# A token loop with ten x buffers and with projections, evictions and score tiles one or two steps later

### What is the reference?

```python
def _L0_attn_ref(x, Q, K, VO):
    xq = jnp.einsum('btd,rd->btr', x, Q)          # rank 64
    xk = jnp.einsum('bue,re->bur', x, K)
    scores = jnp.einsum('btr,bur->btu', xq, xk) / sqrt(dim)
    attn = jax.nn.softmax(scores, axis=2)
    return jnp.einsum('btu,bue->bte', attn, x @ VO)
def _L0_ffn_ref(x, weight):
    w_scale = jnp.mean(jnp.abs(weight)) + EPS
    w_quant = clip(round(weight / w_scale), -1, 1)
    a_scale = jnp.max(jnp.abs(x), axis=-1, keepdims=True) + EPS
    a_quant = round(clip(x / a_scale * 127.0, -128.0, 127.0))
    return jnp.einsum('bsi,oi->bso', a_quant, w_quant) * (w_scale * a_scale / 127.0)
x = x + _L0_attn_ref(_layernorm(x, axis=-1), Q, K, VO)       # x: 4 x 4096 x 1024 float32
x = x + _L0_ffn_ref(_layernorm(x, axis=-1), weight)
```

### What does the change do?

There are ten x buffers where there were eight (the two new ones are `hx`, which is used only later), and the weight tiles are loaded into them in another order. On TensorE the projection of a group stands behind the transposes of one token more, and early score tiles come two steps later. On ScalarE the eviction of a transposed token comes one step later and that of a projection two steps later. On VectorE the maxima follow their score tiles by seven steps, and the shift of a pair comes one token earlier, behind the maxima of its step.

```diff
@@ -17,6 +17,7 @@
 NQ = 16
 NG = 8
 NB = 4
+NX = 10
 MAGIC = 12582912.0
 
 
@@ -31,7 +32,7 @@
 S1_END = {}
 for s, (t, j) in enumerate(S1_ALL):
     S1_END[t // 4] = s + 1
-S1_LAG = 6
+S1_LAG = 7
 
 
 def s1_bank_free(s):
@@ -42,7 +43,7 @@
 
 S1_STEPS = [[] for _ in range(NT + 1)]
 for s, (t, j) in enumerate(S1_EARLY):
-    S1_STEPS[min(4 * j + 5 + t, NT)].append(s)
+    S1_STEPS[min(4 * j + 7 + t, NT)].append(s)
 
 
 def kq_evicted(g):
@@ -140,14 +141,14 @@
 
 
         PT1f = PT[1][:].bitcast(F32)
-        xs = [PT1f[:, 1024 * p:1024 * (p + 1)] for p in range(8)]
+        xs = [PT1f[:, 1024 * p:1024 * (p + 1)] for p in range(8)] + [hx[0][:], hx[1][:]]
         xnT = [PT[0][:, 8192 + 4096 * p:8192 + 4096 * (p + 1)] for p in range(2)]
 
         pb = [es.enter_context(nc.psum_tensor(f"pb{k}", [128, 512], F32)) for k in range(8)]
         pbh = [p[:].bitcast(BF16) for p in pb]
 
         d_kq, d_vo = sem("d_kq"), sem("d_vo")
-        d_x = [sem(f"d_x{p}") for p in range(8)]
+        d_x = [sem(f"d_x{p}") for p in range(NX)]
         d_w = [sem(f"d_w{j}") for j in range(DC)]
         d_r = [sem(f"d_r{p}") for p in range(2)]
         d_o = [sem(f"d_o{p}") for p in range(2)]
@@ -169,11 +170,11 @@
         @block.sync
         def _(e):
             for i in range(NT):
-                if i >= 8:
-                    e.wait_ge((a_xn, g_xn)[i % 2], (i - 8) // 2 + 1)
-                e.dma_start(out=xs[i % 8], in_=xb[128 * i:128 * (i + 1), :]).then_inc(d_x[i % 8], 16)
-            for j in range(DC):
-                e.wait_ge((a_xn, g_xn)[j % 2], (NT - DC + j) // 2 + 1)
+                if i >= NX:
+                    e.wait_ge((a_xn, g_xn)[i % 2], (i - NX) // 2 + 1)
+                e.dma_start(out=xs[i % NX], in_=xb[128 * i:128 * (i + 1), :]).then_inc(d_x[i % NX], 16)
+            for j in (2, 3, 4, 5, 6, 7, 0, 1):
+                e.wait_ge((a_xn, g_xn)[j % 2], ((NT - 1 - j) // NX * NX + j) // 2 + 1)
                 e.dma_start(out=xs[j], in_=wt[128 * j:128 * (j + 1), :]).then_inc(d_w[j], 16)
 
             def load(t):
@@ -207,9 +208,9 @@
             e.wait_ge(g_init, 7)
             e.memset(xqT[64:66, :], 0.0).then_inc(g_init, 1)
             for i in range(1, NT, 2):
-                e.wait_ge(d_x[i % 8], 16 * (i // 8 + 1))
+                e.wait_ge(d_x[i % NX], 16 * (i // NX + 1))
                 e.wait_ge(a_rstd, i // 2 + 1)
-                e.tensor_scalar(out=xn[:, 1024 * i:1024 * (i + 1)], in0=xs[i % 8], scalar1=mv[:, 2 * i:2 * i + 1],
+                e.tensor_scalar(out=xn[:, 1024 * i:1024 * (i + 1)], in0=xs[i % NX], scalar1=mv[:, 2 * i:2 * i + 1],
                                 scalar2=rstd[:, i:i + 1], op0=OP.subtract, op1=OP.mult).then_inc(g_xn, 1)
             e.dma_start(out=VOc[:].rearrange("p (c f) -> p c f", f=1024),
                         in_=vo.rearrange("(c p) f -> p c f", p=128)).then_inc(d_vo, 16)
@@ -235,7 +236,7 @@
 
             def half_stats(i, eh):
                 p = 12 * (i % 2) + 6 * eh
-                own(e.bn_stats(out=st6[:, p:p + 6], in_=xs[i % 8][:, 512 * eh:512 * eh + 512]))
+                own(e.bn_stats(out=st6[:, p:p + 6], in_=xs[i % NX][:, 512 * eh:512 * eh + 512]))
                 return done[0]
 
             def aggregate(i, after):
@@ -272,18 +273,18 @@
 
             both = 0
             for i in range(NT):
-                e.wait_ge(d_x[i % 8], 16 * (i // 8 + 1))
+                e.wait_ge(d_x[i % NX], 16 * (i // NX + 1))
                 if i >= 2:
                     e.wait_ge(v_mv, i - 1)
                 half_stats(i, 0)
                 if i:
                     aggregate(i - 1, both)
                 both = half_stats(i, 1)
-                if i >= 3 and i % 2 == 1:
-                    shift((i - 3) // 2)
                 if i >= S1_LAG:
                     for s in S1_STEPS[i - S1_LAG]:
                         s1_max(s)
+                if i >= 2 and i % 2 == 0:
+                    shift((i - 2) // 2)
             aggregate(NT - 1, both)
             shift(NT // 2 - 1)
             for now in S1_STEPS[NT - S1_LAG:]:
@@ -410,7 +411,7 @@
 
             def normalise(i):
                 e.wait_ge(v_nmr, i // 2 + 1)
-                e.activation(out=xn[:, 1024 * i:1024 * (i + 1)], in_=xs[i % 8], func=AF.Identity,
+                e.activation(out=xn[:, 1024 * i:1024 * (i + 1)], in_=xs[i % NX], func=AF.Identity,
                              bias=nmr[:, i:i + 1], scale=rstd[:, i:i + 1]).then_inc(a_xn, 1)
 
             def evict_xT(i):
@@ -435,10 +436,11 @@
                     rstd_of(i // 2 + 1)
                 if i % 2 == 0:
                     normalise(i)
-                if i >= 1:
-                    evict_xT(i - 1)
-                if i >= 5 and i % 4 == 1:
+                if i >= 2:
+                    evict_xT(i - 2)
+                if i >= 7 and i % 4 == 3:
                     evict_kq(i // 4 - 1)
+            evict_xT(NT - 2)
             evict_xT(NT - 1)
             evict_kq(NG - 1)
 
@@ -637,7 +639,7 @@
             e.wait_ge(d_kq, 16)
             for i in range(NT):
                 xpose(i)
-                if i >= 4 and i % 4 == 0:
+                if i >= 5 and i % 4 == 1:
                     project(i // 4 - 1)
                 for s in S1_STEPS[i]:
                     s1(s)
```

### What does the profiler show before the change?

One profiled execution on the slowest core, in us unless ns is written; L12 is line 12 of the kernel. 1 busy time (PEld: TensorE's weight loads), 2 busy tenths in 40 slices (PEclk: granted clock), 3 DMA queues, 4 the chain that ended last, 5 costly groups with the idle time before them and its releaser, 6 DMA issues.

```text
span 560.9 us, 7803 instructions; the slowest of 8 cores (557.8 to 560.9 us)
## 1 busy us (share of the span) xinstructions
PE 474.8 (85%) x2418; PEld 221.9 (40%) x2418; DVE 271.6 (48%) x508; ACT 193.8 (35%) x325; POOL 85.5 (15%) x46
## 2 busy tenths in 40 slices
PE   0376667599999999999999999999999999866435
PEld 0333433234344444444445444444544444423112
DVE  3667873458687744251432415325153253265442
ACT  1667776356735651313332132332201101101110
POOL 5965776000066000000000000000000000000000
PEclk9966667779999999999999999999999999898578
DMA  8864466950000000002101020110201201220121
GB/s 205 262 206 171 153 222 216 195 119 0 1 2 1 1 1 1 1 1 76 63 13 76 1 75 39 39 75 1 75 39 39 75 39 39 75 75 39 37 75 75
DMA packets 11590, 40.60 MB, mean 72 GB/s; under 512 B 1184, under 2 KB 1184, under 8 KB 11552
## 3 DMA queue, kind: packets, MB, share of 16 engines
q1 hardware_dynamic: 10368, 37.75, 20.0%
q0 software_dynamic: 1184, 2.36, 2.9%
HBM read 34.08 MB, written 8.39 MB: 76 GB/s over the span
## 4 chain that ended last, share of the span: by engine, by line
PE 78%; ACT 6%; issue 5%; DMA 5%; DVE 3%; SPq 0%; DVEq 0%; ACTq 0%
PE pb L567 40%; PE pb L631 11%; PE pb L610 9%; PE pb L559 5%; PE pb L531 5%; PE pb L540 4%; DMA PT<-xb 3%; ACT xn L413 2%; PE pb L522 2%; ACT PT L421 2%; PE pb L581 1%; PE pb L620 1%; DMA hx<-xb 1%; DMA y<-hx 1%; ACT aqT L482 1%
## 5 line engine op out<-in xcount | busy, mean ns | idle before, releaser
L567 PE MATMUL pb<-PT,xn 128*128 128x512 bf16 x1024 | 252.7, 380 | 1.7 <-DVE xqT L271 0.9
L567 PEld LDWEIGHTS pb<-PT,xn 128*128 128x128 bf16 x1024 | 99.5, 98 | 121.8 <-issue 10.6
L452 ACT ACTIVATE PT<-pb 128x512 bf16<-128x512 f32 x128 | 74.3, 598 | 141.9 <-PE pb L559 141.9
L255 DVE TENSOR_REDUCE pmax<-pb 128x1 f32<-128x512 f32 x128 | 86.1, 690 | 45.9 <-PE pb L540 45.7
L323 DVE SCALAR_TENSOR_TENSOR hx<-pb,rinv,hx 128x512 f32<-128x512 f32 x32 | 22.5, 746 | 130.1 <-PE pb L610 117.7
L631 PE MATMUL pb<-wq,aqT 128*128 128x512 bf16 x256 | 64.1, 408 | 23.8 <-ACT aqT L482 23.8
L212 POOL TENSOR_SCALAR xn<-PT,mv,rstd 128x1024 bf16<-128x1024 f32 x16 | 60.3, 3776 | 27.0 <-ACT rstd L409 27.0
L522 PE MATMUL pb<-ident,xn 128*128 128x128 bf16 x256 | 27.0, 272 | 40.9 <-ACT xn L413 40.8
L610 PE MATMUL pb<-VOc,OT 128*128 128x512 bf16 x256 | 59.0, 385 | 0.0
L540 PE MATMUL pb<-xkT,xqT 66*128 66x512 bf16 x128 | 51.9, 409 | 3.6 <-ACT xqT L428 2.9
L459 ACT CAST OT<-pb 128x512 bf16<-128x512 f32 x32 | 18.7, 586 | 104.1 <-PE pb L567 104.1
(11 more groups left out here) (60 smaller groups left out, 249.7 us busy)
## 6 DMA issues: line engine op xcount, KB each, us to landing
PT<-xb SPq DMA_DIRECT2D x32, 512.0 KB, 5.6
hx<-xb SPq DMA_DIRECT2D x16, 512.0 KB, 3.3
y<-hx SPq DMA_DIRECT2D x16, 512.0 KB, 2.8
PT<-wt SPq DMA_DIRECT2D x8, 512.0 KB, 5.6
VOc<-vo POOLq DMA_DIRECT2D x1, 2048.0 KB, 24.7
KQT<-kq POOLq DMA_DIRECT2D x1, 256.0 KB, 9.4
```

Source lines behind the costliest of these rows:

```text
L255: e.reduce_max(out=pmax[:, NG * t + j:NG * t + j + 1], in_=pb[S1_BANK[s]][:], axis=AX).then_inc(v_s1, 1)
L452: e.activation(out=PT[n % 2][:, 512 * kb:512 * kb + 512], in_=pb[2 + kb % 2][:], func=AF.Exp).then_inc(a_exp, 1)
L567: last = e.matmul(pb[c % 2][:], xn[:, 1024 * kb + 128 * c:1024 * kb + 128 * c + 128], PT[n % 2][:, 512 * kb:512 * kb + 512], start=(kb == ...
```

### How fast was the old version?

| | before |
|---|---|
| time, median of 3 runs | 562.5 us (561.49 to 562.84) |
| profiled execution | 562.43 us |
| its span, slowest core | 560.9 us |
| busy PE, DVE, ACT, POOL | 85%, 48%, 35%, 15% of the span |
| PE busy, 42 to 56 us | 9.71 of 14 us, granted clock 0.69 |
| PE busy, 126 to 140 us | 14.00 of 14 us, granted clock 1.00 |

### What happened to the run time?

Faster: a run takes 2.9% less time than it did.

The changed kernel takes 546.4 us (544.88 to 546.58, 4 runs) where the kernel before takes 562.7 us (561.49 to 563.04, 4 runs). The ratio is 0.971, with a 95% interval of 0.970 to 0.9725: 16.3 us less.

The account below looks back on a forecast made before the run. The prediction took a ring of waits, with no engine full, to pace the token loop. 7 steps x 1 us plus 1 to 2 us from buffers and shift gave 562.5 - 8.5 = 554 us, range 549 to 560.

Parts of the forecast that it names:

- which wait goes: Token loop: ScalarE's 19.5 us in 8 waits for projections goes, except some 3.4 us for the last projection.
- about half of 16 us would come back: Token loop: about 16 us of waits can go, not all comes back; the forecast sum takes off 8.5 us.
- the step of 9.5 to 9.8 us: Token loop: expected step between projection starts after the change, where the mean was 10.66 us.
- TensorE's work per group at 8.5 to 9.5 us: Token loop: TensorE, like ScalarE, was put between 8.5 and 9.5 us of work per four tokens.
- The way that was seen to the other side: Later transpose evictions, fuller engines on shared memory and piled-up score tiles lose 3 us: 565 us; chance of slower 0.06.
- The other half of it: Token loop: transposes of token i wait for the eviction of i-2 behind normalisation i, helping to give the gain back.
- the order was put at 1 us a step: Token loop: gain per step against the mean of 10.66 us, counted as 7 steps x 1 us.
- VectorE's 9.5 us per four tokens as a floor of the step: Token loop: VectorE needs 8.0 us per four tokens, with its small operations some 9.5.
- 1 to 2 us from the buffers and the earlier shift: Token loop: two more x buffers and the earlier shift were to bring 1 to 2 us beside the shorter steps.
- the beginning and the tail: First projection stays at about 27 us; seven score tiles behind the last projection, formerly five, hide or cost under 1 us.

### Why the prediction had the direction right and the size wrong

The main cause of the 16.3 us: in the old order ScalarE evicted a projection as soon as TensorE had begun it and stood still 2.0 to 2.5 us in each group of four tokens but the last, and 3.8 us there, 19.5 us in sum. In the new order it does other work in that time (7.2 us in sum are left). TensorE in turn gets its work closer together: at the same low clock it is busy 7.28 of 9.79 us in a step, where it was busy 7.57 of 11.35. It is then granted 0.88 of its clock on average between 40 and 80 us, where it was granted 0.65. A step of four tokens, 11.4 us on the mean before, took 9.79 us where the clock was still low, and 7.5 to 9.0 us where it had risen.

Both parts were shown apart. Matmuls of no use (nobody reads their result), put into TensorE's waits, held the clock at 1.00 from 28 to 84 us: with them the old order took 549.35 us and the new order 541.9 us. So the order alone is worth 7.4 us at the full clock (8.3 us by the two ratios to the kernel before). At the low clock a step is 1.6 us shorter on the mean, which makes an estimate of 7 x 1.6 = 11 us; the clock's part in the 16.3 us is then 5 to 9 us by estimate. No run holds the clock low throughout in the new order, the low-clock steps of the old order lie between 10.92 and 11.86 us, and the old order got more matmuls of no use than the new one, so the split is not sharper than that.

- **Right: which wait goes.** The forecast named ScalarE's 19.5 us of waiting for projections, on the path that sets the end, and said that about half of 16 us would come back. The wait did not go as far as was said: 7.2 us in 6 waits are left, where only the last projection was to be waited for, some 3.4 us; with the clock held at 1.00 it is 2.4 us in 2 waits. All of the gain came in the token loop: the first score matmul behind it started 17.2 us earlier.
- **Wrong: the step of 9.5 to 9.8 us, since the clock was taken as fixed.** This is the step of the forecast that failed: the seven steps between projections took 8.3 us on the mean (10.7 before). The forecast put TensorE's work per group at 8.5 to 9.5 us, from durations at a clock of about 0.7. At a clock of 0.65 the changed kernel has a step like the one forecast, 9.79 us. But TensorE with its work closer together was granted more, and was then busy only 6.0 to 6.3 us in the like steps: eight transposes took 0.61 us for 1.01, a projection 1.89 us for 3.4 to 3.6, and the step fell to 8.49 us, or 7.51 us without queries. By the estimate above (5 to 9 us) this missing term made the larger part of the 7.6 us by which the forecast was too high. The way that was seen to the other side, fuller engines that slow each other on the shared memory, did not show: GpSimd's normalisation took 3780 ns for 3776, VectorE's statistics 664 for 663. The other half of it, transposes that wait for ScalarE's eviction of the token two before, did come (13.3 us in 7 waits), without giving the gain back.
- **Wrong: the step was compared with the wrong one.** 9.5 to 9.8 us is a step with query evictions. It was set against the mean of all old steps, 10.66 us, in which the last one is only 8 us long; the like steps were 10.92 to 11.86 us, 11.4 on the mean. So the order was put at 1 us a step, and it measures 1.6 at the low clock.
- **Wrong: VectorE's 9.5 us per four tokens as a floor of the step.** With the clock held at 1.00 the step is 8.13 us. In the step from 48.62 to 56.76 us of that run VectorE starts a whole group's work (8 statistics, 4 aggregates, 4 maxima and 2 shifts) and is busy 7.75 us. Adding up the durations gives too much, because the records overlap: a statistics operation of 0.69 us starts at 49.48, and the next operation already at 50.09. What holds the step at 8.13 us is ScalarE: between 32 and 80 us it is idle 0.2 us in sum. VectorE and GpSimd are close beside it: VectorE waits in that step for ScalarE's rstd, and GpSimd, though busy throughout, needs 2 x 3.78 = 7.6 us for a group.
- **Wrong in part: 1 to 2 us from the buffers and the earlier shift.** Alone, in the old order, they bring nothing (562.67 us). In the new order, where tokens are used up faster, going back to eight buffers costs about 2 us (548.4 us), and VectorE's waits for x tiles grow from 1.0 to 6.3 us in the execution traced. What the earlier shift is worth in the new order was not tested.
- **Right: the beginning and the tail.** The first projection starts at 27.83 us (27.49 before). From the start of the last projection to the matmuls that spread the row maxima it took 8.22 us before (102.31 to 110.53) and takes 7.47 us now (85.84 to 93.31), although seven score tiles stand behind that projection and not five. That is the clock: the last projection takes 1.89 us for 3.34. With matmuls of no use, where it takes 1.89 us in both orders, the tail is 6.91 us in the old order and 7.47 in the new one, so the longer tail costs 0.6 us, as forecast (under 1 us).

The late eviction of the projection does not make the gain by itself. With it, but with the projection and the transposes' evictions at their old steps, the kernel took 557.0 us: ScalarE then waited 13.8 us for the transposes that TensorE runs behind the projection (3.9 before). Whether the later projection or the later evictions of transposes make up the rest is open, and so is what the later score tiles and maxima and the other order of the weight loads do alone.

### What carries over to other kernels?

In this kernel an engine that evicted a long result as soon as it had been begun made two engines take turns. Where a trace shows such a wait, put that eviction, and those of whatever stands behind the long work in the producer's queue, as many steps later as the producer needs, and look again for the wait, as it may only have moved. When a change brings TensorE's work closer together in a stretch where the granted clock is low, do not cost its work at the old durations: give the sum at both levels of the clock. What the clock costs is quickly seen by filling TensorE's waits with matmuls of no use (12.9 us here with the old order, 4.5 us, 546.4 to 541.9, with the new one).

### What did the runs show of the hardware that the prediction had not counted on?

Matmuls without any use shortened the kernel in both orders. In the old order TensorE was busy 35.66 of 50 us between 40 and 90 us and was granted 0.65; with the useless matmuls it was busy 39.11 of 50 us, with more instructions in the same time (289 for 197), and was granted 1.00. Busy time alone does not show the difference: between 40 and 90 us the changed kernel without such matmuls was busy 35.33 us, no more than the kernel before, with 252 instructions, and was granted 0.88. The means between mix two levels, 1.2 and 2.4 GHz: eight transposes in a row mostly take 1.01 or 0.61 us in these traces.

The granted clock of a row says 1.00 for the first 28 us, but the transposes of that stretch run at the low level. TensorE's timeline of the changed kernel:

```profile
26.11 1.93 PE L524 MATMUL pb<-ident,xn 128*128 128x128 bf16 x16 [1.51 <-ACT PT L422]
...
41.34 0.61 PE L524 MATMUL pb<-ident,xn 128*128 128x128 bf16 x8
```

Sixteen transposes take 1.93 us at 26 us, and two times eight would take 1.22 us at the speed of 41 us. At the start of a trace durations are the surer sign of the clock.
